# One copy of the Toeplitz bias rows, and the first attention layer's bulk loads moved to ScalarE's DMA queue

## The edit

Four things change. (1) `bias_rows` in DRAM holds one copy and not 32, and its two stores are issued ahead of the pairs. (2) A Toeplitz load is one DMA of 128 partitions, each starting one element further on in the same row; partition p then holds the bias of query 127 - p of a tile. (3) So that scores match, layers 1 and 2 hold the queries of each tile last to first: the copy of `qT` out of PSUM reads each tile of 128 columns backwards, and so does the copy that puts the output back. (4) The bias loads of pairs 4 to 7 and the two weight loads of layer 2 are issued by ScalarE in its stream of work, one a pair, and go on its own queue.

```diff
-    bias_dram = nc.dram_tensor("bias_rows", (2, COPIES, H, ROW), F32, kind="Internal").ap()
+    bias_dram = nc.dram_tensor("bias_rows", (2, H, ROW), F32, kind="Internal").ap()

+        def turned(layer, ap):
+            tiles = ap.rearrange("p (t n) -> p t n", n=P)
+            return tiles if layer == 0 else tiles[:, :, ::-1]

         def load_toeplitz(sp, layer, pair):
-            for first in range(0, P, COPIES):
-                row = bias_dram[layer - 1, 0, 2 * pair]
-                sp.dma_start(toeplitz[first:first + COPIES, 2 * pair:2 * pair + 2, :],
-                             bass.AP(tensor=row.tensor, offset=row.offset + P - 1 - first,
-                                     ap=[[H * ROW - 1, COPIES], [ROW, 2], [1, S]])).then_inc(toeplitz_loaded[pair], 16)
+            row = bias_dram[layer - 1, 2 * pair]
+            sp.dma_start(toeplitz[:, 2 * pair:2 * pair + 2, :],
+                         bass.AP(tensor=row.tensor, offset=row.offset, ap=[[1, P], [ROW, 2], [1, S]])
+                         ).then_inc(toeplitz_loaded[pair], 16)
+
+        def store_bias_rows(sp, n):
+            sp.dma_start(bias_dram[n], brow[n][:, 0:ROW]).then_inc(bias_rows_stored, 16)
...
+            sp.wait_ge(brow_done, 1)
+            store_bias_rows(sp, 0)
             sp.wait_ge(y_added, T * NE)
             load_in_weights(sp, 1)
             load_out_weights(sp, 1)
+            sp.wait_ge(brow_ready, 1)
+            store_bias_rows(sp, 1)
             for layer in range(3):
                 for n in range(PAIRS):
...
                         sp.dma_start(qB[(n + 1) % 2][0:DH, :, w], qT[(n + 1) % 2][0:DH, :, w]).then_inc(qB_copied[(n + 1) % 2], 16)
                     if layer == 2:
                         continue
-                    if layer == 0 and n < 2:
-
-                        sp.wait_ge(brow_ready if n else brow_done, 1)
-                        sp.dma_start(bias_dram[n].rearrange("c h n -> h c n"),
-                                     brow[n][:, 0:ROW].unsqueeze(1).to_broadcast([H, COPIES, ROW])
-                                     ).then_inc(bias_rows_stored, 16)
-                    if layer == 0 and n == 2:
+                    if layer == 0 and n < PAIRS - N_BIAS:
+                        continue
+                    if layer == 0 and n == PAIRS - N_BIAS:
                         sp.wait_ge(bias_rows_stored, 32)
-                        load_in_weights(sp, 2)
-                        load_out_weights(sp, 2)
 
                     sp.wait_ge(masked, it.tile(1, TILES[layer] - 1) + 1)
                     if layer == 1:
                         load_toeplitz(sp, 2, n)
-                    elif n + N_BIAS < PAIRS:
-                        load_bias(sp, n + N_BIAS)
...
-                    nc.scalar.copy(qT[it.n % 2][:, :, 0:tiles * P],
-                                   psX16[:, 0:2 * tiles * P].rearrange("p (h n) -> p h n", h=2)).then_inc(qT_copied, 1)
+                    nc.scalar.copy(qT[it.n % 2][:, :, 0:tiles * P].rearrange("p h (t n) -> p h t n", n=P),
+                                   turned(layer, psX16[:, 0:2 * tiles * P]).rearrange("p (h t) n -> p h t n", h=2)
+                                   ).then_inc(qT_copied, 1)
...
-                    nc.scalar.activation(outT[:, it.n, 0:tiles * P], psX[:, 0:tiles * P], ACT.Identity,
+                    nc.scalar.activation(outT[:, it.n, 0:tiles * P].rearrange("p (t n) -> p t n", n=P),
+                                         turned(layer, psX[:, 0:tiles * P]), ACT.Identity,
                                          bias=nvT[:], scale=1 / (PROB_SCALE * VALUE_SCALE)).then_inc(oT_copied, 1)
+
+                def bulk_loads(it):
+                    if not it:
+                        return
+                    if it.n + N_BIAS < PAIRS:
+                        load_bias(act, it.n + N_BIAS)
+                    elif it.n == N_BIAS:
+                        load_in_weights(act, 2)
+                    elif it.n == N_BIAS + 1:
+                        load_out_weights(act, 2)
 
                 def raw_body(before2, before, it, after, after2):
                     exp(before, 1, 3)
+                    bulk_loads(before)
                     exp(it, 0, 0)
```

More of the change, by code:

```diff
@@ L44 @@
 GROUPS = [[b[g:g + 4] for g in range(0, len(b), 4)] for b in BLOCKS[:2]] + [[BLOCKS[2][0:2], BLOCKS[2][2:6]]]
-COPIES = 32
 ROW = S + P
@@ L1738, in mask_tile @@
                         else:
-                            dve.wait_ge(toeplitz_loaded[it.n], 16 * (P // COPIES) * layer)
+                            dve.wait_ge(toeplitz_loaded[it.n], 16 * layer)
                         dve.wait_ge(null_scaled, it.count(1, 1))
```

## What the kernel has to compute

```python
x = x + moe(x, cond)                      # 8 routed experts, 2 shared
for layer in (0, 1, 2):                   # x is (4, 512, 256); 16 heads of 64
    xn = layernorm(x) * g
    q, k, v = xn @ Wq, xn @ Wk, xn @ Wv   # k, v are shared by all heads, one null key is added
    if layer: q, k = l2norm(q) * q_scale, l2norm(k) * k_scale
    # layer 0: a given bias (16, 512, 512) ("raw bias")
    # layers 1, 2: a small network gives h[2n-1, 16]; bias[head, i, j] = h[i - j + n - 1, head] (Toeplitz)
    sim = q @ k.T * scale + bias          # causal
    x = x + layernorm(softmax(sim) @ v @ Wo) * g_out
```

## Where the time went without the edit

| quantity | value |
|---|---|
| time, median of 3 runs | 400.34 us (398.32 to 407.83) |
| time of the profiled execution | 401.53 us |
| its span on the slowest core (core 3) | 399.8 us |
| spans of the eight cores | 385.2 to 399.8 us |
| busy on core 3: PE, DVE, ACT, POOL | 327.0, 301.0, 243.1, 145.4 us |
| share of the chain of waits in the transfer `qB<-qT` | 10% |
| DMA traffic | 37.78 MB |
| bias rows stored to DRAM | 2 DMAs of 1,280 KB, median 19.0 us to landing |
| Toeplitz loads | 64 DMAs of 128 KB |
| bias loads | 8 DMAs of 1,280 KB, median 18.3 us to landing |

### One profiled run, no edit

The page is one execution under the profiler, slowest core; times in us unless marked ns, Lnnn a source line. Parts: engine busy times, 40 slices in busy tenths (PEclk is TensorE's granted clock), DMA queues, the critical chain, the costliest instruction groups (busy, mean ns, idle before and its releaser), DMA issues.

```text
span 399.8 us, 9353 instructions; the slowest of 8 cores (385.2 to 399.8 us)
## 1 busy us (share of the span) xinstructions
PE 327.0 (82%) x3310; PEld 262.8 (66%) x3310; DVE 301.0 (75%) x933; ACT 243.1 (61%) x636; POOL 145.4 (36%) x208
## 2 busy tenths in 40 slices
PE   3499886978782884995999759999989887899893
PEld 2165564448562774884788747898977765588782
DVE  2099999885771764896746487999999377899974
ACT  3267462342690854798550348999998404699960
POOL 3164554366511112210004385555530055565201
PEclk9758999998895987899699888999999999899998
DMA  6937991007499988069220002222322100000000
GB/s 129 179 94 219 329 359 61 1 2 184 88 99 233 196 239 280 16 139 197 62 57 1 0 2 67 68 67 69 78 70 73 36 0 2 7 16 15 17 1 28
DMA packets 20606, 37.78 MB, mean 95 GB/s; under 512 B 4688, under 2 KB 11344, under 8 KB 19536
## 3 DMA queue, kind: packets, MB, share of 16 engines
q1 hardware_dynamic: 20560, 37.18, 37.3%
HBM read 31.99 MB, written 2.88 MB: 87 GB/s over the span
## 4 chain that ended last, share of the span: by engine, by line
PE 37%; DVE 28%; DMA 12%; issue 9%; ACT 5%; POOL 5%; SPq 3%; DVEq 0%; POOLq 0%; ACTq 0%
DMA qB<-qT 10%; PE bank L970 6%; PE bank L804 5%; DVE over L1748 5%; PE bank L958 4%; PE bank L959 4%; DVE over L1758 3%; PE bank L831 3%; DMA over<-in_cond_own_dram 2%; DVE x L1493 2%; PE bank L725 2%; PE bank L989 2%; PE bank L991 2%; PE bank L990 2%; DVE over L1385 2%
## 5 line engine op out<-in xcount | busy, mean ns | idle before, releaser
L1748 DVE CUSTOM_DVE_ANT_0 over<-bank,bias_space,sn 128x512 f32<-128x512 f32 (+3 forms) x160 | 86.5, 553 | 30.0 <-PE bank L959 19.0
L1264 ACT ACTIVATE over<-over,nmax 128x512 f32<-128x512 f32 (+3 forms) x160 | 91.3, 574 | 21.5 <-DVE nmax L1748 21.5
L1758 DVE SCALAR_TENSOR_TENSOR over<-bank,over 128x512 f16<-128x512 f32 (+1 forms) x128 | 73.3, 580 | 13.6 <-ACT over L1274 13.3
L1274 ACT ACTIVATE over<-bank 128x512 f16<-128x512 f32 (+1 forms) x128 | 65.7, 519 | 23.5 <-PE bank L970 22.6
L970 PE MATMUL bank<-ident,over 128*128 128x128 f32 x416 | 68.5, 284 | 6.6 <-DVE over L1758 5.3
L958 PE MATMUL bank<-kh,qT 128*128 128x512 f16 (+3 forms) x160 | 52.4, 336 | 23.9 <-DMA qB<-qT 22.0
L970 PEld LDWEIGHTS bank<-ident,over 128*128 128x128 f32 x416 | 49.6, 146 | 17.5 <-ACT over L1264 8.4
L959 PE MATMUL bank<-kl,qB 65*128 65x512 f16 (+3 forms) x160 | 52.7, 337 | 0.0
L989 PE MATMUL bank<-vh,over 128*128 128x64 f16 x416 | 44.3, 198 | 0.5 <-DVE over L1758 0.5
L991 PE MATMUL bank<-vh,over 128*128 128x64 f16 x416 | 44.2, 198 | 0.0
L990 PE MATMUL bank<-vl,over 128*128 128x64 f16 x416 | 44.2, 198 | 0.0
(11 more groups left out here) (175 smaller groups left out, 734.8 us busy)
## 6 DMA issues: line engine op xcount, KB each, us to landing
bias_space<-in_bias_dram SPq DMA_DIRECT2D x8, 1280.0 KB, 18.3
bias_space<-bias_rows SPq DMA_DIRECT2D x64, 128.0 KB, 2.8
over<-in_experts_dram SPq DMA_DIRECT2D x10, 384.0 KB, 10.9
bias_rows<-over SPq DMA_DIRECT2D x2, 1280.0 KB, 19.0
over<-in_L_cond_Wq_dram SPq DMA_DIRECT2D x2, 1024.0 KB, 8.6
over<-in_L_cond_Wout_dram SPq DMA_DIRECT2D x2, 1024.0 KB, 11.3
qB<-qT SPq DMA_DIRECT2D x14, 128.0 KB, 2.3
wq<-in_L_cond_Wq_dram SPq DMA_DIRECT2D x1, 1024.0 KB, 13.8
```

What stands on the lines that cost most here:

```text
L1264: nc.scalar.activation(w, w, ACT.Exp, bias=nmax[it.n % 2][:, t, h:h + 1], scale=-1.0, accum_out=rsum[it.n % 2][:, t, h:h + 1]).then_inc(ex ...
L1274: nc.scalar.activation(prh[h][:, at:at + n], psT[number % 2][:, 0:n], ACT.Copy, scale=PROB_SCALE).then_inc(prT_high, 1)
L1748: vec.tensor_tensor_reduce(pr[h][:, offs[t]:offs[t] + n], psS[number % 3][:, 0:n], bt, negd, sn[it.n % 2][:, t, h:h + 1], ALU.add, ALU.min ...
L1758: vec.scalar_tensor_tensor(prl[h][:, at:at + n], psT[number % 2][:, 0:n], PROB_SCALE, prh[h][:, at:at + n], ALU.mult, ALU.subtract).then_i ...
```

## A guess before measuring

The prediction took SyncE's one queue, which delays `qB`, to bound layer 0. Up to 23 us plus 2 us saved, less about 4 us for ScalarE's issues and 1 us for late copies, gave 400.3 - 20 = 380 us, range 372 to 389.

## Timing with the edit

The edit saved 4.6% of the run time.

The kernel is faster. The ratio of its time to the time of the kernel before is 0.954 (95% interval 0.948 to 0.961), which is 382 us on 400.34 us. The plain median of its ten runs, 394.61 us, is no measure of it: in some executions the cores of a die run at a lower granted clock and take longer, here in most of the ten, and the ratio leaves those out. The profiled execution took 381.52 us.

The account below looks back on a forecast made before the run.

Parts of the forecast that it names:

- What bounds layer 0 is SyncE's one queue: Layer 0: four `qB` copies wait 13.04, 8.45, 10.07 and 7.16 us behind other transfers on SyncE's queue; most take 2.2 us.
- the rival: Layer 0: DMA engines, not queue order, hold `qB`; copies still take 8 to 13 us, about 404 us; slower given 0.02.
- Up to 23 us between the first and the fourth late copy: Layer 0: these `qB` copies start 69.25 us apart, five pairs without waits take 46 us, so up to 23 us can go.
- Some copies will land late beside the bulk bytes: 1 us: Layer 0: bulk bytes still share the DMA engines with `qB`, so some copies land late, giving back 1 us.
- The last wait, behind Toeplitz loads, loses 2 us: Layer 0's last `qB` wait, 7.16 us: the Toeplitz bytes ahead of it stay, but fewer issues take 2 us off.
- ScalarE's issues cost about 4 us: Layer 0: six issue positions on ScalarE, busy 9.09 of 9.20 us, at 0.5 us each, up to 1.34, cost about 4 us.
- Layers 1 and 2 stay: Layers 1 and 2: time should stay, as reversed copies move the same elements and the Toeplitz bytes are the same.

## Review

### Why the prediction was right, and where its reasons were not

**The main cause.** The gain comes mostly from storing one copy of the bias rows and not 32. Two kernels that differ only in storing 32 copies or one took 396.55 and 383.79 us, 12.8 us apart, of some 18 us that the whole change gave (400.34 x (1 - 0.954)). Each store of 32 copies was 1,280 KB from 16 partitions and took about 19 us to land; one of a single copy is 40 KB and took 2.5 to 3.5 us (medians). In the first 7 us around the large store the 16 DMA engines were busy for 90% of the time at 107 GB/s, against 44% at 126 GB/s with the small one (a bias load is issued in both), and every pair's scores need a small transfer, the `qB` copy, from those same engines. With a store and a bias load ahead of it, it took 13.65 and 9.65 us; with the copies gone and the same bias loads still ahead, neither of these waits was left. Its median is 2.2 us. The bias loads came earlier with it: VectorE's wait for the masked bias fell from 19.7 to 7.8 us on core 3 between the same two kernels.

**The time.** I forecast 380 us, range 372 to 389; by the ratio it is 382. The outcome is right and the size nearly so, but several terms were off and balanced, which is luck in part.

**"What bounds layer 0 is SyncE's one queue": half right.** With the bulk loads alone moved to ScalarE's queue and the large stores kept, the kernel took 0.988 of the time before (0.981 to 0.995), so their place on the queue does cost time. But once the stores are small, that move gives nothing that the runs show. With the bulk loads left on SyncE's queue and all the rest changed the ratio is 0.963 (0.955 to 0.971) against 0.954 (0.948 to 0.961), and from pair 1's copy of `qT` to layer 1's first it took 109.3 us against 109.6. And with the `qB` copy alone on a queue of its own and the stores kept, it still took 9.34 and 8.91 us beside them. That kernel was not faster (ratio 1.001, 0.997 to 1.005), but its time does not judge the queue alone. ScalarE, which issued the copies there, stood idle for about 0.55 us at each (0.67 us in layer 2), and what layer 0 won (8.5 us on cores 0 to 3) was in good part lost in the layers behind (5.3 us). So I had named the rival, that the DMA engines and not the order hold `qB`, and had given it too little weight. It could not turn the change slower, because the change also removes those bytes. The Trainium skill, page "DMA: Bandwidth & Descriptors", section "Issuing engines are not separate DMA queues", says that transfers issued by different engines share the same 16 DMA engines. The 8.91 us on a queue of its own, with the DMA engines busy for 90% of the time, agree.

**"Up to 23 us between the first and the fourth late copy": 17.3 measured.** These two `qB` copies, those of pairs 2 and 7, were 69.25 us apart and are now 51.95 (111.62 to 163.57 us on core 3). A pair without a wait takes 9.0 to 9.4 us, about the 9.20 I had counted. The rest is one wait that the forecast did not have: the copy of pair 6 took 9.17 us, and its pair 15.5 us from one copy of `qT` to the next.

**"Some copies will land late beside the bulk bytes: 1 us": too small by far.** Layer 2's weights now load on the other queue beside the copies of pairs 6 and 7, with Toeplitz loads ahead of each. Over the eight cores pair 6's copy took 6.6 to 9.8 us and pair 7's 4.6 to 12.0 us. With the weights put off to layer 1 no `qB` copy on the chain of waits took over 5.4 us, and the kernel took 373.62 us, 0.941 of the time before instead of 0.954; from pair 1's copy of `qT` to layer 1's first it took 100.7 us instead of 109.6. So this term was some 5 us by the ratios and 9 us by the traces. Before, the weights had been issued at 137 to 141 us on core 3 and pair 6's copy at 172.88, so the two did not meet.

**"The last wait, behind Toeplitz loads, loses 2 us": 0.5 on core 3, and longer elsewhere.** On core 3 it went from 7.16 to 6.62 us. Its bytes stayed, as said. On six of the other seven cores it grew, on core 7 from 5.13 to 12.03 us, for the weights beside it.

**"ScalarE's issues cost about 4 us": none measured.** Four of the six places in which ScalarE now issues a load show it plainly: in the pairs that hold them, each copy of `qT` follows the last after 9.0 us, once 9.4, where pairs without an issue took 9.0 to 9.1 us before. An issue of a bias load takes 0.33 to 0.39 us on its queue, and the next activation starts 0.02 us after it starts. That ScalarE is busy for 9.09 of 9.20 us did not make these issues costly. It is another matter where ScalarE first waits for its own copy and then issues, as in the kernel with the `qB` copy on its queue: there pairs follow each other every 9.5 us.

**"Layers 1 and 2 stay": right.** From layer 1's first copy of `qT` to the end core 3 took 164.0 us before and 163.7 after. The reversed copies of `qT` take 998 ns against 996 (median), those of the output 682 ns in both, over all layers. The new form of the Toeplitz loads, with the stores still in 32 copies, gave a ratio of 0.986 (0.977 to 0.995), and part of that can be the fewer issues in layer 0: 12 loads in a row had held SyncE for 5.46 us ahead of the last `qB` copy, and three hold it for 2.33.

**What stays open.** The kernel with `qB` alone on a queue of its own was some 3 us shorter in the trace over all layers, by the sum of what layer 0 won and the others lost, yet no shorter in its times. What the late `qB` copies and the late bias loads are each worth was not separated. Whether the gain of the reads, from one copy instead of 32, or of the fewer issues makes the 1.4% of the new loads was not separated.

### What to carry to other kernels

When a small transfer on the critical path lands late, ask both what is ahead of it in its queue and what fills the DMA engines: a queue of its own cures only the first, and the engine that issues on it may pay for it. Bytes that are written only to give a later read a convenient address pattern can often be saved by turning the order of the data instead, and a negative step in a copy out of PSUM that is made anyway was free here (998 against 996 ns). After moving bulk loads, look at what they now run beside: here 5 to 9 us were lost by two weight loads that were not needed until a layer later. And measure a stage to its end: a stretch that stopped at pair 7's copy missed the wait that had moved behind it.

### What the runs showed of the hardware that was not expected

- A store of 1,280 KB from 16 partitions took 19 us to land in the kernel before, where a bias load of the same size on ScalarE's queue took 6.8 us after (medians); with the store under way the DMA engines were busy for 90% of the time for 107 GB/s.
- Reading 128 overlapping rows from one copy was not slower: a Toeplitz load of 512 KB lands in 3.8 us (median), where each of four loads of 128 KB took 2.8 us.
- A bias load issued by ScalarE did not hold up its activations: 0.02 us from the issue's start to the next activation's. A `qB` copy that it issued behind a wait for its own copy of `qT` did: the next activation started 0.52 us after the issue's start.
- A pair with a late copy had a granted clock of 0.78 and PE busy for 11.35 us with 132 matmuls; a pair without had 1.00 and 9.00 us with 134.
